# Output projection of both attentions in groups of four heads, as split fp32r products, and an earlier turn of the next x in the first attention

## The chip, the cores and the metric

The program runs on one core of one Trainium2 chip. The metric is the device time of one execution in microseconds (us), lower is better. Times of a kernel are medians of several executions; a profile is one further execution with its own time.

## The reference, cut to what matters

The input is `x` of 8 sentences of 512 tokens by 256 features, in fp32. Four stages follow each other, each with a residual:

```python
x = x + attn_a(layernorm(x))   # 16 heads of 64, linear distance bias, causal softmax, w_out 1024x256, b_out
x = x + ffn(layernorm(x))      # rms norm, gate, best 2 of 8 experts, swiglu, 256 -> 512 -> 256
x = x + attn_b(layernorm(x))   # 8 heads of 128, rotary q and k, causal softmax, w_ao 8x128x256
x = x + ffn(layernorm(x))      # the same weights again
# the end of attn_a:
out = jnp.einsum('bhij,bhjd->bhid', attn, v)          # per head
out = out.transpose(0, 2, 1, 3).reshape(b, n, 1024)
return out @ w_out + b_out
```

In both attentions the concatenated heads are 1024 wide, and the output projection is a product of 512 x 1024 by 1024 x 256 for each sentence.

## The kernel before, in words

The stages run one after the other: the first attention (A) to about 1005 us, the experts after it to 1272, the second attention (B) to 2110, its experts to the end. Each engine has one in-order queue of instructions written out by hand; engines wait for each other by semaphores alone. The order in a queue is therefore the order of the Python loops in `tensor`, `scalar`, `vector`, `gpsimd` and `sync` of each stage.

**Steps.** An attention has `NB` = 8 sentences `bt` of 8 steps `p`; u = 8 bt + p counts all 64. In A a step does two heads (`hl` = 0, 1; h = 2u + hl), in B one head. PE is TensorE: in a step of A it does, for each of its two heads, the scores of the head after next in four blocks of queries (`scores`, the largest first, L585 and L586), interleaved with the turn of this head's probabilities (`turn_p`, 128x128 transposes, L600), then half of a projection of Q or K of a later step (`proj_qk`, L531 to L533; in some steps `proj_v`), and at the end of the step `attend(u)` (L616): the two heads' outputs, 128 rows of 512 tokens, into PSUM bank 6. `heads(u)` on ScalarE (ACT) copies bank 6 to `OT[:, u % 8]`, so that `OT` holds the eight 128-row chunks of a sentence. B is alike with one head of 128 rows a step, a score block being L1344 and L1345, attend L1374, the projection with rope.

**The chain through a step.** After a score block, VectorE (DVE) adds the distance table and takes the row maximum (`maxima`, L917; L1691 in B); ScalarE takes the exponentials from it (`exps`, L759; L1506 in B) and the row sums; DVE inverts the sums (`invert`); GpSimd (POOL) scales the probabilities (`scale`, L1096); PE turns them; ScalarE copies them out (`copy_p`, L770). ScalarE also rounds Q and K to fp32r (L750, "casts"), DVE takes what the rounding lost (`low`, L893) and copies K to the other half of the partitions (`copy_k`, L902). Products that must be as exact as fp32 are made of three fp32r products, high x high, low x high and high x low. The projection of the heads was not among these: it was one product of fp32 operands.

**Projection before.** `outproj(bt, half)` (A: L626, its matmuls L638; B: L1394) projects a whole sentence, in two halves of 256 tokens each, both into bank 7: 2 blocks of 128 tokens by 8 chunks are 16 fp32 matmuls of 256 columns, which the profile shows as 32 records. In A both halves stand in step p = 0 of the next sentence, one behind each head's projections; in B both stand at the end of its step 0, before and after `proj`. DVE adds each half to the residual stream (`residual`, L932, L1704). The last sentence's two halves stand in the experts, one after the second expert slot's up projection (`up(1)`), one after `down(0)`.

**The next x.** In A, DVE takes the statistics of the next sentence's x in the first steps of p = 0 (`stats`, L861), POOL works out 1/deviation (`deviation`), DVE normalises four token blocks in p = 1 (`normal`, L878), PE turns x in two parts at the end of each head of p = 1 (`xpose`, L500, into bank 7), ScalarE rounds it (`x_high`, L740) and DVE takes the rest (`x_low`, L883). In B the same is done for the next sentence in steps 0 to 5, and x normalised by `normal` (L1667) with POOL's `rstd` (L1811).

**Gating.** After each sentence's projection the sentence is normalised again and gated in later steps of the next sentence (`gate_in`, `gate_high`, `gate_turn`, `gate_logits` L659, and lists by POOL). In B's step p = 1 ScalarE also weighs the experts' results for a later sentence (`weigh`, L1556).

**Loads.** SyncE (SP) issues them: the W1 weights of the experts, half of them (`W1_STAY` = 4 of 8) staying in SBUF from A and the rest loaded from DRAM before the experts start, the bias rows `BR` (L2322, L2324) that the first expert matmul (L2043) reads, `WO` for B during the experts, and at B's start x, and the rope table `tab` (L1938).

## Time and profile before

| | |
|---|---|
| median of 3 runs | 2409.39 us (2406.78 to 2412.99) |
| profiled execution, its own time | 2408.41 us |
| its span in the trace | 2406.5 us |
| mean granted clock of PE in the span, as a share of full speed | 0.967 |

The span is what the trace covers from the first to the last instruction; the 1.9 us between it and the execution's time lie before and after. In the rows further below, PE is the matmuls and PEld the weight loads of TensorE, DVE is VectorE, ACT ScalarE, POOL GpSimd, SP the queue of SyncE. A row's "(x...)" counts instructions; L12 is line 12 of the kernel; out<-in are the names of the buffers. "<-" in brackets names what ended an engine's idle time before the row and how long that was.

### The profile page before, as it was taken

To read this page: it belongs to the slowest core of one execution; us is meant where nothing else is said; L and a number is where in the kernel's file an instruction comes from. 1 tells how busy PE (TensorE), PEld (TensorE's weight loads), DVE (VectorE), ACT (ScalarE), POOL (GpSimd) and SP (SyncE) were. 2 spreads that over 40 slices of the span, in tenths; PEclk is the share of its full clock that TensorE was granted. 3 is DMA by queue.
4 is the path that set the end of the run, shared out by engine and by line. 5 is a ranking of instruction groups with operands and counts; after the bars stand their busy time and mean duration, and the time that the engine had idled before them with its cause. 6 is when DMAs were issued, how large, how long until landed. Compare 5 with 4: busy or idle time off the path is not lost.

```text
span 2406.5 us, 38394 instructions
## 1 busy us (share of the span) xinstructions
PE 2155.0 (90%) x11652; PEld 1728.6 (72%) x11652; DVE 1501.9 (62%) x4317; ACT 1453.3 (60%) x3769; POOL 1289.4 (54%) x1450
## 2 busy tenths in 40 slices
PE   6898989898989899898996899999999999889993
PEld 5576767676767777677885787777877778667782
DVE  6666666666666666555764666566566665646665
ACT  4676767676767676543442767667576666624443
POOL 3664454545555554466652556565656655446661
PEclk8999999999999999999997999999999999899996
DMA  3220000000000000323341001010010000422426
GB/s 121 97 106 27 1 27 1 27 1 21 8 18 11 10 10 21 157 84 83 109 132 55 18 19 45 10 36 27 18 45 10 18 19 1 198 53 80 156 88 234
DMA packets 55140, 132.34 MB, mean 55 GB/s; under 512 B 12256, under 2 KB 30208, under 8 KB 53920
## 3 DMA queue, kind: packets, MB, share of 16 engines
q1 hardware_dynamic: 37216, 92.58, 10.6%
q0 software_dynamic: 17728, 37.32, 5.5%
q8 instruction: 102, 1.67, 0.3%
q14 instruction: 94, 0.77, 0.1%
HBM read 81.51 MB, written 48.35 MB: 54 GB/s over the span
## 4 chain that ended last, share of the span: by engine, by line
PE 59%; ACT 13%; DVE 9%; POOL 9%; issue 6%; DMA 3%; SPq 0%; another core or an unknown queue 0%; ACTq 0%; POOLq 0%; DVEq 0%
PE bank L616 5%; PE bank L638 5%; PE bank L2073 4%; PE bank L600 4%; PE bank L1394 3%; ACT P L759 3%; PE bank L1374 3%; PE bank L585 2%; ACT P L1506 2%; PE bank L586 2%; PE bank L2048 2%; PE bank L2047 2%; PE bank L2049 2%; PE bank L1359 2%; POOL slotD L290 2%
## 5 line engine op out<-in xcount | busy, mean ns | idle before, releaser
L1096 POOL TENSOR_TENSOR P<-P,rc 128x128 f32<-128x128 f32 (+3 forms) x512 | 356.0, 727 | 391.7 <-DVE rc L925 386.4
L917 DVE CUSTOM_DVE_ANT_0 P<-bank,tab 128x512 f32<-128x512 f32 (+3 forms) x512 | 241.3, 485 | 123.4 <-PE bank L586 117.3
L759 ACT ACTIVATE P<-P,mn 128x128 f32<-128x128 f32 (+3 forms) x512 | 281.5, 552 | 43.8 <-DVE mn L917 40.8
L770 ACT COPY PT<-bank 128x512 f32<-128x512 f32 (+1 forms) x384 | 194.0, 516 | 130.2 <-PE bank L600 122.1
L1860 POOL TENSOR_TENSOR q<-rf,q 128x512 fp32r<-128x512 f32 x128 | 162.6, 1293 | 170.5 <-ACT q L1489 167.6
L1853 POOL TENSOR_TENSOR rf<-rp 128x512 f32<-128x512 f32 x128 | 163.6, 1279 | 166.9 <-DVE rp L1684 164.8
L600 PE MATMUL bank<-cst,P 128*128 128x128 f32 x1280 | 211.3, 280 | 36.3 <-ACT PT L770 19.2
L585 PE MATMUL bank<-q 128*128 128x512 f32 (+3 forms) x512 | 186.7, 375 | 50.0 <-DVE mn L917 28.3
L2277 POOL DMA_INDIRECT yD<-Yf,place x142 | 139.4, 982 | 136.0 <-ACT Yf L2137 124.2
L600 PEld LDWEIGHTS bank<-cst,P 128*128 128x128 f32 x1280 | 154.3, 143 | 68.9 <-POOL P L1096 25.2
L2123 ACT ACTIVATE sgf<-glf 128x256 f32<-128x256 f32 x142 | 59.3, 417 | 208.2 <-DVE glf L2194 208.2
L893 DVE TENSOR_TENSOR q<-bank,q 64x512 fp32r<-64x512 f32 x256 | 175.9, 687 | 8.6 <-ACT q L750 2.6
L308 POOL DMA_INDIRECT Gf<-hD,idx x142 | 138.9, 978 | 77.8 <-issue 40.7
L1506 ACT ACTIVATE P<-P,mn 128x128 f32<-128x128 f32 (+3 forms) x256 | 140.9, 553 | 47.7 <-DVE mn L1691 47.7
L1691 DVE CUSTOM_DVE_ANT_0 P<-bank,tab 128x512 f32<-128x512 f32 (+3 forms) x256 | 117.8, 485 | 72.8 <-PE bank L1345 71.7
L750 ACT CAST q<-bank 64x512 fp32r<-64x512 f32 x256 | 146.7, 573 | 13.6 <-PE bank L533 10.4
L616 PE MATMUL bank<-PT,V 128*64 128x512 f32 (+3 forms) x1024 | 154.0, 443 | 0.9 <-ACT PT L770 0.9
L586 PE MATMUL bank<-q 128*128 128x512 f32 (+3 forms) x512 | 154.9, 328 | 0.0
L1374 PE MATMUL bank<-PT,V 128*128 128x512 f32 (+3 forms) x512 | 152.8, 442 | 0.9 <-ACT PT L1526 0.9
L1526 ACT COPY PT<-bank 128x512 f32<-128x512 f32 (+1 forms) x192 | 94.4, 517 | 97.0 <-PE bank L1359 96.0
L1516 ACT ACTIVATE P<-P,rc 128x128 f32<-128x128 f32 (+3 forms) x256 | 123.0, 551 | 48.9 <-DVE rc L1699 48.6
L2073 PE MATMUL bank<-W2f,ATf 128*128 x568 | 149.5, 386 | 0.0
(230 smaller groups left out, 5989.2 us busy)
## 6 DMA issues: line engine op xcount, KB each, us to landing
hD<-hh SPq DMA_DIRECT2D x16, 512.0 KB, 2.6
W1lf<-w1lD SPq DMA_DIRECT2D x2, 4096.0 KB, 12.9
yg<-yD SPq DMA_DIRECT2D x14, 512.0 KB, 4.4
X<-in_x SPq DMA_DIRECT2D x8, 512.0 KB, 4.6
stage<-in_w SPq DMA_DIRECT2D x8, 512.0 KB, 3.6
w1hD<-W1A SPq DMA_DIRECT2D x8, 512.0 KB, 2.6
w1lD<-stage SPq DMA_DIRECT2D x8, 512.0 KB, 3.6
rD<-xn SPq DMA_DIRECT2D x8, 512.0 KB, 2.9
```

Source lines behind the costliest of these rows:

```text
L585: e.matmul(o, QS[:, k, hl, ts], KS[:, k, hl, 0:w], start=True, stop=False)
L586: i = e.matmul(o, QS[:, k, hl, ts], KL[:, k, hl, 0:w], start=False, stop=True)
L600: i = e.transpose(o[:, at:at + 128], P[:, h % 3, OFF[t] + cc * 128:OFF[t] + cc * 128 + 128], ident)
L616: i = e.matmul(bank[6][64 * hl:64 * hl + 64, cc * 128:512], V[:, g % 2, cc, col:col + 64], PT[:, hl, PTO[cc]:PTO[cc] + w], start=cc == 0, ...
L759: i = e.activation(ps, ps, ACT.Exp, bias=mn[:, pb, t:t + 1], scale=-1.0, accum_out=rs[:, pb, t:t + 1])
L770: e.copy(PT[:, h % 2, PTO[cs[0]]:PTO[cs[0]] + w], bank[4 + n % 2][:, 0:w]).then_inc(q.a_pt, 1)
L893: e.tensor_tensor(L, bank[j][own, :], H.bitcast(F32), ALU.subtract).then_inc(v_q, 1)
L917: e.tensor_tensor_reduce(out=P[:, pb, OFF[t]:OFF[t] + w], in0=score(h, t), in1=tab[:, 512 - w:512], scale=-SLOPES[h % 16], scalar=3e38, op ...
L1096: i = e.tensor_tensor(ps, ps, rc[:, h % 3, t:t + 1].broadcast_to([128, w]), ALU.mult)
L1374: i = e.matmul(bank[6][:, cc * 128:512], V[:, g % 2, cc, col:col + 128], PT[:, u % 2, PTO[cc]:PTO[cc] + w], start=cc == 0, stop=cc == TT - 1)
L1506: i = e.activation(ps, ps, ACT.Exp, bias=mn[:, pb, t:t + 1], scale=-1.0, accum_out=rs[:, pb, t:t + 1])
L2073: i = e.matmul(o, AT[:, k, kc], W2[:, ex, kc].rearrange("p x n -> p (x n)"), start=False, stop=kc == 1)
```

## The change

**Projection by parts.** `OT` holds four heads of 128 rows twice: what ScalarE's copy rounds to fp32r (`head_high`, in the place of `heads`) and what it lost, taken by DVE from the same bank (`head_low`, in each step but the first, behind the first maximum of the next step in A and behind the last of it in B). WO is split alike, by ScalarE (`wo_high`) and DVE (`wo_low`), in four pieces during u = 1, 2 of A and u = 2, 3 of B. `project` makes a group g of four chunks and one half of the tokens: 2 token blocks x 4 chunks x 3 products = 24 fp32r matmuls of 256 columns, into bank 6, which it shares with `attend`. It stands in every step with u % 4 = 0 from u = 4 on (p = 0 and p = 4): in A half 0 behind the projections of the first head and half 1 in the second head behind its second score block, in B half 0 behind `turn_p(u, 1)` and half 1 behind `turn_p(u, 2)`. Each half is added by DVE's `residual`, and attend of these steps waits for both. The last group stands in the experts as before.

**The next x in A.** From the second sentence on, statistics of the x after next are taken in step p = 7, 1/deviation too, x is normalised in the first head of p = 0, its first part turned at the end of p = 0's second head, its second at the end of p = 1's first. The first sentence stays as it was.

**Places.** `W1_STAY` is 2 instead of 4; two experts' high W1 (1 MB) load after the last scores of A. At B's start the third x and the raw WO (1 MB) are issued between the first fetch and the rope table. `BR` lies elsewhere in the first experts. Some semaphores are merged.

```diff
-W1_STAY = 4
+W1_STAY = 2
...
+        def wo_high(e, WOr, ph, n):
+            cs = slice(2 * n, 2 * n + 2)
+            e.wait_ge(d_wo, 16 * ph + 16)
+            e.copy(WO[:, cs], WOr[:, cs]).then_inc(a_whi, 1)
+
+        def wo_low(e, WOr, WOl, ph, n):
+            cs = slice(2 * n, 2 * n + 2)
+            e.wait_ge(a_whi, 16 * ph + 12 + n + 1)
+            e.tensor_tensor(WOl[:, cs], WOr[:, cs], WO[:, cs].bitcast(F32), ALU.subtract).then_inc(v_wlo, 1)
+
+        def project(e, q, WOl, OT, ph, g, half):
+            o, c0 = bank[6], g % 2 * 4
+            e.wait_ge(q.v_ol, 4 * g + 4)
+            e.wait_ge(v_wlo, 16 * ph + 16)
+            if half:
+                e.wait_ge(q.v_x1, 2 * g + 1)
+            for t2 in range(2):
+                t = half * 2 + t2
+                for n in range(4):
+                    rows = slice(t * 128, (t + 1) * 128)
+                    H, L = OT[:, n, rows], OT[:, 4 + n, rows]
+                    wh, wl = WO[:, c0 + n], WOl[:, c0 + n]
+                    y = o[:, t2 * 256:t2 * 256 + 256]
+                    e.matmul(y, H, wh, start=n == 0, stop=False)
+                    e.matmul(y, H, wl, start=False, stop=False)
+                    i = e.matmul(y, L, wh, start=False, stop=n == 3)
+            i.then_inc(q.m_y, 1)
+
+        def head_high(e, q, OT, u):
+            e.wait_ge(q.m_o, u + 1)
+            if u > 3:
+                e.wait_ge(q.m_y, 2 * (u // 4))
+            e.copy(OT[:, u % 4], bank[6][:]).then_inc(q.a_o, 1)
+
+        def head_low(e, q, OT, u):
+            e.wait_ge(q.a_o, u + 1)
+            e.tensor_tensor(OT[:, 4 + u % 4], bank[6][:], OT[:, u % 4].bitcast(F32), ALU.subtract).then_inc(q.v_ol, 1)
...
+                def x_half(bt, p, hl):
+                    kc = 2 * p + hl - (1 if bt else 2)
+                    return kc if kc in (0, 1) and bt + 1 < NB else None
...
                         if u:
-                            e.wait_ge(q.a_o, u)
+                            e.wait_ge(q.v_ol, u)
+                        if u > 3 and u % 4 == 0:
+                            e.wait_ge(q.v_x1, u // 2)
...
                                 scores(h + 2, 2)
+                                if u > 3 and u % 4 == 0 and hl:
+                                    outproj(u // 4 - 1, 1)
                                 turn_p(h, 1)
...
-                            if p == 1 and nx:
-                                xpose(bt + 1, hl)
-                            if p == 0 and bt:
-                                outproj(bt - 1, hl)
+                            if x_half(bt, p, hl) is not None:
+                                xpose(bt + 1, x_half(bt, p, hl))
+                            if u > 3 and u % 4 == 0 and hl == 0:
+                                outproj(u // 4 - 1, 0)
...
+                        elif bt + 1 < NB and at in (1, 2, 3, 4):
+                            normal(0, bt + 1, at - 1)
+                        if bt + 2 < NB:
+                            if at in (70, 71, 72, 73):
+                                stats(0, bt + 2, at - 70)
+                            elif at == 74:
+                                gather_stats(0, bt + 2)
...
                                     if t == 3:
                                         invert(h + 1)
+                                        if u and hl == 0:
+                                            head_low(e, q, OT, u - 1)
+                                    if u > 3 and u % 4 == 0 and hl and t == 2:
+                                        residual(u // 4 - 1, 1)
                                     between(u, 4 * hl + 3 - t)
...
+                            if u > 3 and u % 4 == 0 and hl == 0:
+                                residual(u // 4 - 1, 0)
                             if u + 2 < NU:
                                 low(u + 2, hl)
...
-                        if p == 0 and bt + 1 < NB:
-                            deviation(0, bt + 1)
+                        if u == 0:
+                            deviation(0, 1)
+                        if p == 7 and bt + 2 < NB:
+                            deviation(0, bt + 2)
...
                             turn_p(u, 1)
+                            if u > 3 and u % 4 == 0:
+                                outproj(u // 4 - 1, 0)
                             scores(u + 1, 1)
                             scores(u + 1, 0)
                             turn_p(u, 2)
...
-                        if p == 0 and bt:
-                            outproj(bt - 1, 0)
+                        if u > 3 and u % 4 == 0:
+                            outproj(u // 4 - 1, 1)
                         if u == 0:
                             proj(2)
                         if u + 3 < NU:
                             proj(u + 3)
-                        if p == 0 and bt:
-                            outproj(bt - 1, 1)
...
+                                if u and t == 3:
+                                    head_low(e, q, OT, u - 1)
                                 between(u, 3 - t)
+                                if u > 3 and u % 4 == 0 and t == 2:
+                                    residual(u // 4 - 1, 0)
...
+                        if u > 3 and u % 4 == 0:
+                            residual(u // 4 - 1, 1)
                         between(u, 4)
-                        if p == 0 and bt:
-                            residual(bt - 1, 0)
...
-                    outproj(BL, 0)
+                    outproj(2 * BL + 1, 0)
...
+                    head_low(e, q, OT, NU - 1)
                     x_low(0)
                     x_low(1)
                     act(0)
                     act(1)
-                    residual(BL, 0)
+                    residual(2 * BL + 1, 0)
```

## Rows read from the trace of the kernel before

**Rows 1.** The profile's first part: busy time, share of the span, instructions.
```profile
PE 2155.0 (90%) x11652; PEld 1728.6 (72%) x11652; DVE 1501.9 (62%) x4317; ACT 1453.3 (60%) x3769; POOL 1289.4 (54%) x1450
```

**Rows 2.** Stretches of A, attend to attend: length, busy times, PEclk, DMA, GB/s.
```profile
284.13:307.88 23.75, 23.75 (x130) 19.74 (x129) 10.06 (x34) 11.52 (x31) 14.32 (x18) 1.00 0.01 1
307.88:322.14 14.26, 11.32 (x73) 8.43 (x72) 10.87 (x33) 8.36 (x23) 5.63 (x9) 1.00 0.01 1
322.14:339.11 16.97, 14.44 (x78) 11.29 (x77) 11.88 (x36) 11.60 (x32) 9.40 (x16) 0.90 0.00 1
...
353.53:366.88 13.35, 12.27 (x85) 9.97 (x84) 9.51 (x27) 11.14 (x29) 6.99 (x11) 1.00 0.24 79
...
sum 121.87, PE 112.54 PEld 88.47 DVE 79.04 ACT 85.67 POOL 62.25; mean PE 14.07 PEld 11.06 DVE 9.88 ACT 10.71 POOL 7.78
```

**Rows 3.** The chain that ended last, in A and at the experts' start.
```profile
346.05 2.18 ACT P L759 x8
...
365.27 1.68 PE bank L659 x16
...
1012.77 6.92 PE bank L638 x32
```

**Rows 4.** Timeline of PE in A, steps 1 and 2 of sentence 2.
```profile
319.46 0.39 PE L585 MATMUL bank<-q 128*128 128x256 f32 x1 [2.15 <-DVE mn L917]
...
320.14 0.48 PE L531 MATMUL bank<-xTh,Wh 128*128 128x512 f32 x1
...
321.61 0.60 PE L500 MATMUL bank<-cst,xn 128*128 128x128 f32 x4
322.14 2.38 PE L616 MATMUL bank<-PT,V 128*64 128x512 f32 x16
327.05 0.47 PE L585 MATMUL bank<-q 128*128 128x512 f32 x1 [2.53 <-DVE q L902]
```

**Rows 5.** A stretch of step 2 in A, columns as in rows 2.
```profile
328.00:332.00 4.00, 4.00 (x19) 3.63 (x18) 2.92 (x12) 2.35 (x6) 3.51 (x7) 0.57 0.02 4
```

**Rows 6.** Stretches of B, attend to attend: steps 5, 0, the sum.
```profile
1672.96:1690.72 17.76, 14.92 (x76) 11.71 (x75) 11.12 (x26) 13.02 (x33) 10.77 (x12) 1.00 0.00 0
...
1708.73:1731.50 22.77, 22.07 (x107) 18.53 (x106) 11.21 (x30) 10.12 (x26) 14.84 (x14) 1.00 0.01 1
sum 100.45, PE 94.25 PEld 77.05 DVE 63.14 ACT 67.86 POOL 60.99; mean PE 11.78 PEld 9.63 DVE 7.89 ACT 8.48 POOL 7.62
```

**Rows 7.** Timeline of PE in B, a score block.
```profile
1635.43 0.28 PE L1344 MATMUL bank<-q 128*128 128x256 f32 x1
1635.55 0.28 PE L1345 MATMUL bank<-q 128*128 128x256 f32 x1
```

**Rows 8.** Timeline of ACT in A, step 2.
```profile
323.39 1.17 ACT L750 CAST q<-bank 64x512 fp32r<-64x512 f32 x2
```

**Rows 9.** Timeline of DVE in A, step 2.
```profile
325.19 0.69 DVE L883 TENSOR_TENSOR xTl<-bank,xTh 128x512 fp32r<-128x512 f32 x1 [2.39 <-ACT xTh L740]
...
325.92 0.87 DVE L902 CAST q<-q 64x512 fp32r<-64x512 f32 x2
```

**Rows 10.** Timeline of DVE in B, step 0.
```profile
1722.27 0.74 DVE L1667 TENSOR_SCALAR xn<-X,mv,rstd 128x256 f32<-128x256 f32 x2 [7.88 <-POOL rstd L1811]
```

**Rows 11.** Timeline of ACT in B, step 1.
```profile
1644.61 3.29 ACT L1556 ACTIVATE yg<-yg,w 128x256 f32<-128x256 f32 x8
```

**Rows 12.** Timeline of SP, before the experts and at B's start.
```profile
998.95 0.34 SPq L2322 DMA_DIRECT2D BRf<-bD  x1
...
1276.62 0.43 SPq L1938 DMA_DIRECT2D tab<-in_c_rope  x1
```

**Rows 13.** Timeline of PE, the first expert matmuls.
```profile
1007.78 0.79 PE L2043 MATMUL bank<-BRf,on 128*128 128x512 f32 x1 [0.69 <-issue]
```

**Rows 14.** Timeline of DVE at B's start.
```profile
1295.86 0.69 DVE L1682 TENSOR_TENSOR rp<-bank,tab 128x512 f32<-128x512 f32 x1 [8.87 <-PE bank L1299]
```

More of the change, by code:

```diff
@@ L1387, in outproj @@
                                 e.wait_ge(r_st, 9)
-                        e.wait_ge(q.a_o, 8 * bt + 8)
-                        if bt == 0 and half == 0:
-                            e.wait_ge(d_wo, 32)
-                        for t2 in range(2):
-                            t = half * 2 + t2
-                            for ch in range(8):
-                                i = e.matmul(bank[7][:, t2 * 256:t2 * 256 + 256], OT[:, ch, t * 128:(t + 1) * 128],
-                                             WO[:, ch], start=ch == 0, stop=ch == 7)
-                        i.then_inc(q.m_y, 1)
-                    def gate_turn(bt, kc):
-                        e.wait_ge(q.a_h, bt + 1)
-                        if kc == 0:
-                            e.wait_ge(q.v_x1, 2 * bt + 2)
                         else:
@@ L1602, in scalar @@
                             gate_in(bt - 1)
+                        if u in (2, 3):
+                            for n in range(2):
+                                wo_high(e, WOr, 1, 2 * u - 4 + n)
                         if p == 3 and bt:
@@ L1796, in vector @@
                             rope(u + 3, 1)
-                        if p == 0 and bt:
-                            residual(bt - 1, 1)
+                        if u in (2, 3):
+                            for n in range(2):
+                                wo_low(e, WOr, WOl, 1, 2 * u - 4 + n)
                         between(u, 5)
@@ L2181, in vector @@
                 def vector(e, late):
-                    residual, stats, gather_stats, normal, top = late
+                    residual, stats, gather_stats, normal, top, OT = late
                     def x_low(a):
```

198 lines of the change are left out of this document (99 added, 99 removed).

## Prediction

> **What bounds the kernel now.** I read four views. The page's first part shows PE busy 90% of the span and no other engine above 62% [rows 1], so the question is where PE pauses and what fills its time. The stretches of one sentence of the first attention (A), from one attend to the next, show eight steps u = 8 bt + p that differ widely [rows 2]: step p = 0 takes 23.75 us and PE never pauses in it; steps 1 and 2 take 14.26 and 16.97 with PE busy 11.32 and 14.44. The chain shows why step 0 is long: one half of the projection is 6.92 us of PE [rows 3], two halves 13.8, which leaves 9.9 for the plain step. Steps 1 and 2 pause because DVE is late: the third score of step 1 waits 2.15 us for a maximum, the first of step 2 waits 2.53 us for DVE's copy of K [rows 4], and in step 2 the granted clock falls to 0.90 (0.57 in 328 to 332, between the two levels 1.2 and 2.4 GHz), after pauses of PE, which costs 4 x (1 - 0.57) = 1.7 us [rows 2, 5]. The second attention (B) is tighter: its sentence takes 100.45 us with PE busy 94.25, step 0 alone 22.77 [rows 6].
>
> **The projection itself.** Removed per half: 16 fp32 matmuls (32 records), 6.92 us [rows 3], in two half-groups now 24 fp32r matmuls each of 256 columns. The trace has fp32r matmuls of 256 columns with a stationary operand of their own in B's scores: successive starts are 0.12 us apart [rows 7]. So 24 x 0.12 = 2.9 us per half-group. Bounds: 0.107 (256 columns at half of a 0.216 us record of the old form, 6.92/32) gives 2.6; 0.23, were each as long as a record of 512 columns, gives 5.5. I take 2.9, from the same shape. Per sentence PE then has 4 x 2.9 = 11.6 instead of 13.8: only 2.2 us less. The rest must come from pauses.
>
> **Attention A, sentences 1 to 6, step by step.** Half of the projection leaves step 0 for step 4.
> *Step 0*: PE work 9.9 + 5.8 + 0.44 for the x turn that comes here (0.53 from the turn's start to attend's [rows 4]) = 16.2. At its end ScalarE needs for the second head exps (2.2), the casts of Q (1.17) and x_high (0.6, from the casts' end to x_low's start), DVE then x_low (0.69) and the copy of K (0.87) [rows 3, 8, 9], and the next step's first score waits for that copy: 5.5 after the last copy of P (some 0.4), against PE's own projection, turn and attend of 1.4 + 0.44 + 2.3 [rows 4]. So 5.9 - 4.1 = 1.8 of waiting remains, the old one of step 2 [rows 4] a step sooner. 23.75 becomes 18.0: -5.7.
> *Step 1*: the four normals leave it, but the second x turn's x_low stands on DVE between the two heads, behind ScalarE's exps, casts and x_high; the next head's maximum is late by some 2.5, like the 2.15 of now. PE 9.9 + 0.44 + 2.5 = 12.85: -1.4.
> *Step 2*: its first wait is gone, PE work 12.7; whether the clock still falls I can't read, so I count half of the 1.7: 13.6, -3.4. Bounds 12.7 and 14.4.
> *Step 4*: 9.9 + 5.8, the gate's turn 0.44 and logits 1.7 [rows 3] = 17.8 against 13.35 [rows 2]: +4.45; its old pause for ScalarE is filled.
> *head_low* (128 x 512 out of PSUM on DVE, the same form as x_low, 0.69 [rows 9]) comes once in each of 126 steps, behind the first maximum, waiting for ScalarE's copy of the head; behind it queue the other three maxima, and for them exps. It costs nothing where PE's new work or gate_in on ScalarE covers it (steps 0, 3, 4), and about 0.6 in steps 5, 6, 7, where exps wait for maxima; step 7 also gets the stats of the next x. +1.75. Bounds per step: 0 and 0.69.
> Sum: -5.7 - 1.4 - 3.4 + 4.45 + 1.75 = -4.3 a sentence. I count it for the last sentence too, where no x is turned: 7 x -4.3 = -30. The first sentence only gains work: 5.8 of projection in step 4, of which some 3 falls into pauses, and eight splits of WO of 0.6 to 0.7 on ScalarE and DVE, a third of it seen: +4.5 (bounds 0 and 11).
>
> **The experts' starts.** Two projections of 6.92 become 2.9 and stand on the chain there [rows 3]: -8.0; head_low of the last head stands ahead of the first x_low: +0.6. So -7.4, twice.
>
> **Attention B, sentence.** *Step 0*: DVE's normals start at 1722.27, after 7.88 us of waiting for POOL's rstd [rows 10]. The long projection covered that wait; now it is the bound: four normals at 0.37 [rows 10] and residual 1 (0.69) follow, 2.2 us, and with 0.6 for head_low in step 7 attend starts at 1725.1 instead of 1731.5: -6.4, say -6.3. *Step 1*: DVE's ropes and stats no longer hide behind the second half; the maximum comes late, by something under the 2.15 of A [rows 4]: +1.7. *Step 2*: in step 1 ScalarE runs weigh, 3.29 us [rows 11], ahead of the copy of the head; with ScalarE late, the head's copy and then PE's last turn slip: +2.45 (sentences 1 to 5 alone). *Step 4*: +5.85 of PE; *step 5*: DVE was 2.84 us late there (17.76 with PE busy 14.92 [rows 6]), and half of it is absorbed: -1.6. *Steps 3 and 7*: +0.7. Sum +2.8 a sentence; five of these, +0.3 for the sixth, -2 for the last (no normals), +4.5 for the first as in A: +17.
>
> **Edits at nothing.** The 1 MB of W1 that now loads after the last scores goes out ahead of the bias rows, whose issue is at 998.95; the first expert matmul starts 8.8 us later [rows 12, 13]. Were that cover gone, it would cost its transfer. The rope table queues behind X and WO (1.5 MB more); it is issued at 1276.62, its first reader starts at 1295.86 [rows 12, 14], 19 us. Bank 7 loses two users, so x turns and gate turns wait for less.
>
> **Sum.** A: -30 + 4.5 - 7.4 = -33. B: +17 - 7.4 = +10. Together -23 against the profiled run's own 2408.4 us (span 2406.5): 2385; the median shown is 1 us higher, so I say 2386. What this measurement can tell from no change is about 0.3%, 7 us.
>
> **Rivals.** *A deeper gain*: ScalarE keeps up, and the waits at the end of step 0 and in step 1, with the slow clock, all go: 1.8 + 2.5 + 0.8 in six sentences, -31: 2355. For it: only the order of the queues makes these waits; against: x_high stands behind exps and casts in both. *B gives all back*: its step 4 is absorbed nowhere (+1.6), ScalarE's delay of step 2 goes on into step 3 (+1.5) and head_low shows in two more steps (+0.8): +3.9 in six sentences, +23: 2409, no change. For it: PE is busy 94% there, and all four engines wait for each other in turn. *Slower, by bank 6*: heads and projection share one bank now, and each half-group must be taken out by DVE's residual before the next half or the next attend may write. If PE has nothing else to do just then, it stands still for 2 x 0.69 in each of 30 groups: +41, 2427. It decides from 1.0 us a group (23 + 7 = 30 us). For it: DVE takes its work in order, and the copies of K and Q stand between. Against it: three scores and a turn, 1.4 us, lie between the halves, so I counted nothing.
>
> The Trainium skill (Perfetto Trace Analysis, Matmuls) says that independent matmul groups should rotate through different PSUM banks, so that one is evacuated while the next is computed. By that rule the change, which moves the projection out of bank 7 into the heads' own bank, would be the slower rival; no row of the kernel before shows the two in one bank.
>
> **How the numbers follow.** The forecast's own range, from the bounds of the clock, of the step sums and of half the head_lows, is 2368 to 2401, chance 0.52; the deeper gain 0.17; B gives all back 0.16; slower 0.15. So faster by over 0.3%: 0.69, within: 0.16, slower: 0.15. To leave out no more than 2 in 10 the range reaches from the deeper gain to half way to the slower rival: 2350 to 2416, with 5 us below the deeper gain for its own size.
>
> **What would show it.** In the changed profile: 24 records of 0.12 us a half-group; A's step 0 near 18 us, step 4 near 18, a sentence near 121.9 - 4.3 = 117.6 [rows 2]; PE still waiting for the copy of K at the start of step 1; B's sentence near 103, its step 0 near 16.5 with PE waiting for residual 1. Wrong would make it: a record of 0.2 us or more, PE pauses around each residual, or DVE over 75% busy.

## The result, and the profile after

| | before | after |
|---|---|---|
| median of 10 runs, taken in turn | 2410.5 us (2406.8 to 2418.0) | 2429.9 us (2423.3 to 2438.7) |
| ratio, 95% interval | | 1.0077 (1.0060 to 1.0095) |
| profiled execution, its own time | 2408.41 us | 2430.19 us |
| span, mean granted clock | 2406.5 us, 0.967 | 2428.3 us, 0.959 |

The changed kernel is slower by 0.8%, where 1% faster was forecast. Split by the starts of the first attend and the ends of the last one of each attention, the 21.8 us between the two spans lie here:

| stage | before | after | measured | forecast |
|---|---|---|---|---|
| A, with the start of the kernel | 1005.2 | 1015.4 | +10.2 | -25.5 |
| experts after A | 321.1 | 312.3 | -8.8 | -7.4 |
| B | 783.5 | 807.8 | +24.3 | +17 |
| experts after B | 296.7 | 292.7 | -4.0 | -7.4 |

The first part of the page of the changed kernel answers to [rows 1]: PE has 8 us less to do, DVE 87 us more, and PE stands idle 30 us longer.

```profile
PE 2146.6 (88%) x12164; PEld 1730.3 (71%) x12164; DVE 1588.8 (65%) x4485; ACT 1456.7 (60%) x3777; POOL 1284.6 (53%) x1450
```

The stretches of sentence 6 of A after the change, from one attend to the next, with the columns of [rows 2]: steps 0, 1, 2, 4, 5 and the sum.

```profile
787.88:803.99 16.11, 16.11 (x118) 13.83 (x117) 13.56 (x32) 9.27 (x24) 10.71 (x14) 1.00 0.02 2
803.99:820.73 16.74, 12.10 (x70) 8.91 (x69) 10.24 (x31) 11.86 (x32) 8.57 (x12) 0.91 0.02 2
820.73:834.21 13.48, 13.07 (x77) 9.97 (x76) 11.09 (x35) 10.05 (x28) 9.25 (x15) 0.99 0.00 0
...
848.64:866.43 17.79, 17.79 (x134) 15.71 (x133) 10.62 (x30) 11.27 (x29) 6.98 (x11) 1.00 0.08 31
866.43:880.68 14.25, 11.93 (x76) 8.89 (x75) 11.33 (x47) 9.75 (x27) 6.39 (x9) 1.00 0.00 1
...
sum 118.70, PE 110.17 PEld 87.53 DVE 83.85 ACT 85.55 POOL 61.36; mean PE 13.77 PEld 10.94 DVE 10.48 ACT 10.69 POOL 7.67
```

This is the shortest of sentences 1 to 6, 3.2 us below [rows 2]. In steps 0 and 4 PE is busy throughout. Step 1 is where the pauses now stand, and with them the low clock (the lower of the two levels, 1.2 of 2.4 GHz), here a mean of 0.91. Before, the low clock stood in step 1 of two sentences and in step 2 of two others. PE's timeline there shows the same two waits as [rows 4], for DVE's copy of K and for a maximum, both within one step:

```profile
808.56 0.47 PE L646 MATMUL bank<-q 128*128 128x512 f32 x1 [2.20 <-DVE q L948]
...
817.09 0.38 PE L646 MATMUL bank<-q 128*128 128x256 f32 x1 [2.44 <-DVE mn L963]
```

The other sentences of A are longer: 119.5, 127.0, 119.2, 126.6 and 122.5 us for sentences 1 to 5 (before 121.5 to 123.1). Two things are added to them. In sentences 2, 4 and 5 the clock falls in steps 5 and 6, here in sentence 5:

```profile
743.59:759.26 15.67, 13.35 (x76) 10.13 (x75) 11.49 (x47) 11.06 (x30) 6.39 (x9) 0.90 0.01 2
759.26:774.23 14.97, 14.84 (x77) 10.47 (x76) 8.10 (x27) 9.21 (x26) 5.51 (x8) 0.87 0.00 0
```

Before, these steps took 13.25 and 13.12 in that sentence, at full clock; one step 5 of the six had the low clock then too (sentence 3, 14.84 us). What grew ahead of the fall is a pause of PE in step 5. The first fence is PE's timeline of the kernel before, in a step 5 at full clock; the second is that of the changed kernel, in the step shown above.

```profile
864.48 0.39 PE L585 MATMUL bank<-q 128*128 128x256 f32 x1 [1.16 <-DVE mn L917]
...
865.53 0.33 PE L600 MATMUL bank<-cst,P 128*128 128x128 f32 x1 [0.38 <-ACT PT L770]
```

```profile
753.72 0.39 PE L646 MATMUL bank<-q 128*128 128x256 f32 x1 [1.60 <-DVE mn L963]
...
755.06 0.33 PE L661 MATMUL bank<-cst,P 128*128 128x128 f32 x1 [0.67 <-ACT PT L817]
```

The other addition is a stall in steps 0 and 1 of sentences 2 and 4 of A, and in step 1 of sentence 2 of B. The stretches of step 1 (sentence 2) and step 0 (sentence 4) of A, then of the step in B; without a stall these take 16.7, 16.1 and 15.4 us:

```profile
310.26:329.93 19.67, 13.54 (x68) 10.42 (x68) 11.80 (x36) 12.83 (x36) 7.42 (x10) 0.83 0.01 1
538.71:557.91 19.20, 16.17 (x117) 13.82 (x116) 12.74 (x31) 8.04 (x20) 12.92 (x17) 1.00 0.02 1
...
1532.66:1561.53 28.87, 16.25 (x66) 12.40 (x67) 10.56 (x31) 12.16 (x31) 11.95 (x14) 0.76 0.01 1
```

In the timelines of POOL, PE, ACT and DVE in that step of B ("remote" stands where the profile finds nothing on this core that released the instruction):

```profile
1538.22 1.09 POOL L295 DMA_INDIRECT slotD<-cst,dI  x1 [0.17 <-issue]
...
1539.53 0.41 PE L1425 MATMUL bank<-cst,P 128*128 128x128 f32 x2
...
1542.31 0.39 PE L1385 MATMUL bank<-WhB,xTl 128*128 128x512 f32 x1
1553.91 0.80 PE L1383 MATMUL bank<-WhB,xTh 128*128 128x512 f32 x1 [11.21 <-ACT V L1551]
...
1551.96 0.37 ACT L1582 COPY PT<-bank 128x256 f32<-128x256 f32 x1 [7.82 <-remote]
...
1551.92 0.42 DVE L1747 CUSTOM_DVE_ANT_0 P<-bank,tab 128x256 f32<-128x256 f32 x1 [11.84 <-remote]
```

PE's turn was done at about 1539.9, and ACT's copy of it starts at 1551.96; the scores that DVE's maximum reads were done by 1539.5, and the maximum starts at 1551.92. By this profile PE's signals reached the others 12 us late, and PE then waited for them. Four scatters of token numbers by POOL (`put_ids`, small transfers to places given by a list) go out just there. The kernel before has one such stall, in the same step of B: 18.19 us against 13.38. In A it has none, though its scatters stand at the same places of POOL's order (every step 0 of sentences 1 to 6 takes 23.75).

In B the stretches of sentence 5, steps 0, 1, 2, 4, 5 and the sum, with the columns of [rows 6]:

```profile
1834.44:1850.69 16.25, 14.35 (x91) 12.00 (x90) 8.71 (x26) 7.28 (x19) 11.26 (x11) 1.00 0.01 2
1850.69:1866.04 15.35, 13.94 (x66) 10.90 (x67) 8.83 (x27) 10.11 (x26) 10.95 (x13) 1.00 0.02 1
1866.04:1875.73 9.69, 8.36 (x43) 6.50 (x42) 8.10 (x20) 9.11 (x23) 5.21 (x5) 1.00 0.00 0
...
1885.00:1902.29 17.29, 16.23 (x112) 14.44 (x111) 8.98 (x35) 8.85 (x22) 7.96 (x6) 1.00 0.18 63
1902.29:1918.50 16.21, 14.81 (x75) 11.79 (x74) 9.54 (x24) 12.10 (x29) 10.43 (x12) 1.00 0.01 1
...
sum 102.06, PE 93.36 PEld 76.49 DVE 66.79 ACT 67.73 POOL 60.80; mean PE 11.67 PEld 9.56 DVE 8.35 ACT 8.47 POOL 7.60
```

Against [rows 6] PE has 0.9 us less to do in the sentence, and it takes 1.6 us longer. Its step 0 is now set by DVE's normals, which wait for POOL's rstd as in [rows 10] and end with the second residual just ahead of attend at 1850.69:

```profile
1848.36 0.74 DVE L1723 TENSOR_SCALAR xn<-X,mv,rstd 128x256 f32<-128x256 f32 x2 [4.68 <-POOL rstd L1875]
...
1849.86 0.68 DVE L1761 TENSOR_TENSOR X<-bank,X 128x512 f32<-128x512 f32 x1
```

The first sentences have no x or projection to gain from: A's takes 111.2 us (before 101.9), B's 88.5 (before 77.1).

### The profile page after: what moved, and what is told of

Read it like the earlier page. It is cut to its first block and busy times, and to the rows that moved or that the text cites. A ratio compares the mean times of both kernels' runs of the same rounds, so it can differ in the third digit from the quotient of the medians.

```text
span 2428.3 us, 39674 instructions
## 1 busy us (share of the span) xinstructions
PE 2146.6 (88%) x12164; PEld 1730.3 (71%) x12164; DVE 1588.8 (65%) x4485; ACT 1456.7 (60%) x3777; POOL 1284.6 (53%) x1450
## 5 line engine op out<-in xcount | busy, mean ns | idle before, releaser
L963 DVE CUSTOM_DVE_ANT_0 P<-bank,tab 128x512 f32<-128x512 f32 (+3 forms) x512 | 237.9, 483 | 121.7 <-PE bank L647 113.6
L646 PE MATMUL bank<-q 128*128 128x512 f32 (+3 forms) x512 | 187.6, 377 | 62.9 <-DVE mn L963 36.8
L679 PE MATMUL bank<-PT,V 128*64 128x512 f32 (+3 forms) x1024 | 161.6, 460 | 4.4 <-ACT PT L817 4.4
L646 PEld LDWEIGHTS bank<-q 128*128 128x128 f32 x512 | 99.6, 195 | 86.1 <-DVE mn L963 46.0
L797 ACT CAST q<-bank 64x512 fp32r<-64x512 f32 x256 | 146.5, 572 | 13.5 <-PE bank L594 10.3
L464 PE MATMUL bank<-WO,OT 128*128 128x256 f32 x512 | 147.2, 287 | 5.7 <-DVE OT L479 5.7
```

What stands on the lines that cost most here:

```text
L464: e.matmul(y, H, wh, start=n == 0, stop=False)
L646: e.matmul(o, QS[:, k, hl, ts], KS[:, k, hl, 0:w], start=True, stop=False)
L963: e.tensor_tensor_reduce(out=P[:, pb, OFF[t]:OFF[t] + w], in0=score(h, t), in1=tab[:, 512 - w:512], scale=-SLOPES[h % 16], scalar=3e38, op ...
```

## The experiments

All ratios are to the kernel before, run in turn with it on the same chip. A row of a window in what follows is always a stretch from attend to attend.

**Which of the copies on DVE.** In A, `x_low` goes behind the copy of K, at the end of steps 0 and 1:

```diff
-                            if x_half(bt, p, hl) is not None:
+                            if bt == 0 and x_half(bt, p, hl) is not None:
                                 x_low(bt + 1, x_half(bt, p, hl))
...
                             copy_k(u + 2)
+                        if bt and p < 2 and nx:
+                            x_low(bt + 1, p)
```

> In A, from the second sentence on, VectorE's x_low is moved behind copy_k at the end of steps p = 0 and p = 1; nothing else differs from the changed kernel. Theory: x_low, which waits for ScalarE's x_high, stands ahead of the copy of K and of the next head's first maximum and so makes both waits of step 1 (2.2 and 2.4 us); without them step 1 falls from 16.9 us to about 12.5 and, as the pauses go, the granted clock falls less often: some 30 us less, 2400 (2393 to 2408). Rival: ScalarE's own exponentials and casts are late anyway, the waits stay with other names and step 1 stays above 15.5: 2424 to 2432.

Measured: 1.0001 (0.9981 to 1.0020), so 18 us better than the change. Steps 1 and 5 of sentence 3:

```profile
439.06:451.09 12.03, 10.70 (x70) 8.07 (x69) 9.81 (x31) 10.88 (x30) 8.50 (x12) 1.00 0.02 2
...
497.31:513.90 16.59, 14.71 (x76) 11.31 (x75) 11.32 (x47) 11.16 (x30) 6.21 (x9) 0.80 0.01 2
```

Step 1 fell from 16.9 to 12.0: both waits were due to `x_low` standing ahead of the copy and the maximum. That is shown. Two things took part of it back in this trace. Step 5 of the same sentence rose from 14.23 to 16.59, at a clock of 0.80; over all of A, the time at the low clock rose from 62.9 to 78.5 us. And the stalls grew: steps 0 and 1 take 20.93 and 21.03 in sentence 2 and 21.04 and 14.32 in sentence 4, some 21 us more than in the other sentences, where the changed kernel lost 8.8.

**head_low behind the last maximum**, on top of that edit:

```diff
                                     if t == 3:
                                         invert(h + 1)
-                                        if u and hl == 0:
-                                            head_low(e, q, OT, u - 1)
+                                    if u and hl == 0 and t == 0:
+                                        head_low(e, q, OT, u - 1)
```

> As the run with x_low moved late, and head_low in A stands behind the last of the first head's four maxima instead of behind the first. Theory: in A's steps 5 and 7 head_low holds the maxima back (14.26 and 13.63 us, against 13.26 and 13.05 without head_low), and the pause in step 5 is what brings the slow clock there (up to 16.6); with it moved steps 5 and 7 come to 13.3 and 13.1 and the time falls by 15 to 25 us from 2416, ratio to the kernel before 0.990 to 0.994. Rival: the copies of Q and K behind it are then late by the same 0.69, or the clock falls at other pauses: ratio 0.998 to 1.002.

Measured: 0.9962 (0.9948 to 0.9976). Steps 1 and 5 of sentence 3:

```profile
434.15:445.92 11.77, 10.72 (x70) 8.08 (x69) 9.50 (x31) 10.89 (x30) 8.49 (x12) 1.00 0.02 2
...
493.51:506.77 13.26, 11.66 (x75) 8.85 (x75) 10.37 (x46) 9.76 (x27) 6.24 (x9) 1.00 0.01 2
```

Step 5 is back at its length of before, 13.25 or 13.26 in all six sentences, where 14.25 stood at full clock: the place of one DVE instruction of 0.69 us, ahead of three maxima, had cost that 1.0 us. In this trace no step 5 has the low clock, and A as a whole has 32.6 us of it (28.7 before the change). But the order of step 5 decides only how often the low clock comes. With WO's split on POOL, below, step 5 is as in the changed kernel and at full clock in all six sentences; in the best kernel, below, it is as in this run and has the low clock in two. Step 5 of sentence 5 in these two:

```profile
743.80:758.06 14.26, 11.94 (x76) 8.90 (x75) 11.34 (x47) 9.76 (x27) 6.40 (x9) 1.00 0.01 1
...
722.54:737.47 14.93, 13.34 (x75) 10.31 (x74) 11.09 (x47) 11.04 (x30) 6.45 (x9) 0.88 0.00 1
```

Over the traces of all kernels told of here, the low clock falls into step 5 in 30 of 54 sentences with `head_low` ahead of the maxima (PE's pause 1.60 us), in 5 of 18 with it behind them (1.46 us), and in 1 of 12 where there is none (1.16 us; the kernel before and the next run). So the move makes the low clock rarer and doesn't end it. The gain over the run before, 9 us, was smaller than expected. The stalls don't explain that: steps 0 and 1 of sentence 2 take 21.41 and 21.04, much as there. The two traces show more than the medians, since the execution traced there lay 9 us above its kernel's median and the one here 4 us below.

**No head_low at all.** This kernel leaves out the heads' low parts; the third product takes the rounded heads a second time, so that PE's work stays the same:

```diff
-            e.wait_ge(q.v_ol, 4 * g + 4)
+            e.wait_ge(q.a_o, 4 * g + 4)
...
-                    i = e.matmul(y, L, wh, start=False, stop=n == 3)
+                    i = e.matmul(y, H, wh, start=False, stop=n == 3)
...
-                                        if u and hl == 0:
-                                            head_low(e, q, OT, u - 1)
```

> VectorE's head_low is left out and the third product uses the rounded heads a second time in its place, so TensorE's work is the same and the projection lacks the heads' low parts. Theory: head_low is mostly hidden; it shows where maxima or attend wait for it (0.5 us at B's steps 0 and 4, 0.4 to 1 us in A's steps 5 and 7, 0.7 in the experts): 15 to 25 us less, 2405 to 2415. Rival: each of its 126 copies of 0.69 us lies on the path: 87 us less, 2343.

Measured: 0.9940 (0.9922 to 0.9959), 33 us better than the change, more than expected, but far less than the 87 us of the 128 instructions (0.68 each) that leave DVE, or the 64 us by which its busy time falls. Step 5 of sentence 3 again stands at its old length and at full clock:

```profile
495.58:508.83 13.25, 11.66 (x75) 8.86 (x74) 10.36 (x45) 9.74 (x27) 6.45 (x9) 1.00 0.01 2
```

In B, step 0 takes 15.9 and step 5 15.6 without it, 0.3 and 0.6 less: this is what `head_low` costs there. Some of the 33 us is in the stalls (the step of 28.87 in B takes 24.14), so it isn't the price of `head_low` alone.

**The split of WO on POOL** instead of DVE, and one step later, in both attentions:

```diff
-                            if u in (1, 2):
-                                wo_low(e, WOr, WOl, 0, 2 * u + hl - 2)
...
+                        if u in (2, 3):
+                            for n in range(2):
+                                wo_low(e, WOr, WOl, 0, 2 * u - 4 + n)
```

> The low parts of WO are made by GpSimd in place of VectorE, in both attentions, nothing else. Theory: on VectorE each pair holds the next maximum back by some 2.5 us in B's steps 3 and 4 of the first sentence and by some 1 to 2 us in A's steps 1 and 2: 6 to 9 us less, 2422. Rival: the steps of the first sentence are long for the projection's own work, or GpSimd is then late with the scaling and the rope: no change, 2427 to 2433.

Measured: 1.0063 (1.0042 to 1.0085), which overlaps with the interval of the change. The traces are clearer. On DVE, in step 3 of B's first sentence after the change, two pieces stand ahead of the next maximum:

```profile
1359.96 1.99 DVE L448 TENSOR_TENSOR WOl<-WOr,WO 128x512 fp32r<-128x512 f32 x2 [0.52 <-ACT WO L443]
1361.87 0.68 DVE L1747 CUSTOM_DVE_ANT_0 P<-bank,tab 128x512 f32<-128x512 f32 x1
```

With POOL doing it, steps 3 and 4 of that sentence are:

```profile
1351.05:1365.98 14.93, 10.58 (x43) 8.61 (x42) 9.15 (x22) 8.94 (x24) 9.63 (x9) 0.77 0.00 1
1365.98:1384.00 18.02, 15.38 (x91) 13.71 (x90) 8.08 (x19) 8.19 (x22) 7.64 (x7) 0.91 0.00 0
```

Step 3 was 16.87, so 1.9 us are gained, but step 4 was 16.52 and loses 1.5. In A the first sentence shrinks from 111.2 to 107.2. In the other traces with the split on DVE that sentence takes 110.1 to 111.8, so the split, by its engine or its place, was a cause of the first sentence's loss in A; in B the delay only goes elsewhere.

**B as before**, with the change in A alone:

```diff
-                        if u > 3 and u % 4 == 0:
-                            outproj(u // 4 - 1, 1)
+                        if p == 0 and bt:
+                            outproj(bt - 1, 0)
...
+                        if p == 0 and bt:
+                            outproj(bt - 1, 1)
```

(with `OT`, WO and the residuals in their old form there)

> In B the projection is made as in the kernel before (a whole sentence at step 0, fp32, bank 7, no head_low, no split of WO), A and the first experts stay as in the changed kernel. Theory: the loss sits in B (807.8 us against 783.5 by the profiles, less 4 in its experts): 20 us less, 2410, the time of before. Rival: the loss sits in A, whose gain of 30 us never came, and B only moves waits about: 2425 to 2432.

Measured: 1.0008 (0.9989 to 1.0027), 17 us better than the change. B takes 784.0 us again (783.5 before), its experts 294.4 instead of 292.7. So by the traces the change costs 24 us in B and gives back 2 behind it, by the medians 17 in all: shown by taking it out.

**The next x as before**, with the projection by parts:

```diff
-                    kc = 2 * p + hl - (1 if bt else 2)
+                    kc = 2 * p + hl - 2
...
+                        if bt + 1 < NB:
                             if at in (0, 1, 2, 3):
-                                stats(0, 1, at)
+                                stats(0, bt + 1, at)
```

> The projection by parts is kept in both attentions, and in A the next x is taken as in the kernel before (statistics at step 0, normalised in step 1, both turns in step 1). Theory: the early turn of x gained nothing, its two waits only moved from steps 1 and 2 to step 1 twice; then step 1 falls to about 14.3, step 2 rises to about 15 to 16.7, and the time stays at that of the changed kernel: ratio 1.004 to 1.010. Rival: the move is what costs A its gain: ratio 0.995 to 1.002; or it is worth what was forecast (4 to 5 us a sentence): 1.016 and more.

Measured: 1.0151 (1.0136 to 1.0166), 18 us worse than the change: against my expectation, the earlier x does gain. Steps 1 and 2 of sentence 3:

```profile
441.09:459.60 18.51, 12.92 (x73) 9.58 (x72) 13.45 (x34) 12.44 (x35) 10.11 (x13) 0.91 0.02 1
459.60:474.69 15.09, 12.94 (x77) 9.77 (x77) 11.33 (x36) 10.65 (x29) 9.26 (x15) 1.00 0.00 1
```

This run tells what the projection by parts alone does to a sentence of A: step 0 -8.1 (15.67 against 23.75), step 1 +4.3, step 2 -1.6, step 4 +4.4, step 5 +1.0 and the low clock on top. What the shorter step 0 gives, steps 1 and 4 take back: step 4 because half of the projection now stands there, step 1 because PE waits there for DVE, 2.92 us for the normalised x and 2.67 for a maximum, where it had waited 0.79 and 2.15 before the change:

```profile
450.32 0.66 PE L561 MATMUL bank<-cst,xn 128*128 128x128 f32 x4 [2.92 <-DVE xn L924]
...
455.34 0.39 PE L646 MATMUL bank<-q 128*128 128x256 f32 x1 [2.67 <-DVE mn L963]
```

The long projection had been the time in which DVE caught up.

**The best of these**: `x_low` and `head_low` as above, WO's split on POOL in A, and B as before.

> As the run with head_low moved, WO's low parts in A made by GpSimd, and B with the projection of the kernel before. If the gains of A and of the old B add: 17 us less from B, 2 to 4 from WO, ratio to the kernel before 0.981 to 0.987. Rival: what A gains is given back by the clock or in the stalls later: ratio 0.992 to 1.000.

Measured: 0.9850 (0.9822 to 0.9878), 2379.3 us: faster than both kernels, as expected. A takes 925.6 us (944.4 before), the experts after it 313.9 (321.1). The stalls of A are still there, in sentence 2 (step 0 18.91, step 1 19.94, where others have 16.7 and 11.8) and in sentence 4 (21.39 and 13.25), so some 17 us lie there yet, and the low clock still comes in step 5 of two sentences (15.16 and 14.93).

**The stalls.** The first idea was that they belong to a place in PE's own stream of instructions, counted in records. To shift it, 64 fp32 matmuls of 8 columns were added ahead of the attention. A load of PE's instructions appears, by its count, as one packet of 16384 bytes, and the 64 (128 matmul records and 128 weight loads) make one packet more, 108 for 107. So in another kernel 32 were added, half a packet; there the idea was that a stall comes where such a load is late:

```diff
                     keep_warm(e, idT[:, 0], 24)
+                    for _ in range(64):
+                        e.matmul(bank[5][:, 0:8], idT[:, 0], idT[:, 0, 0:8], start=True, stop=True)
```

> 64 more fp32 matmuls of 8 columns (128 records of TensorE) stand at the very start of TensorE's queue, nothing else differs from the changed kernel. In all profiles of its kind so far TensorE's signals come late by 3 to 12 us at the same counts of its records: about 1500 and 2918 (step 0 of sentences 2 and 4 of A) and 7975 (steps 1 and 2 of sentence 2 of B, there also where B is of the old form). Theory: these stalls belong to the place in TensorE's own instruction stream; then with 128 records more they come some 128 records, about a step, earlier in the work, and their sizes may change. Rival: they belong to the work of that step (its data, or the scattered ids of GpSimd that begin there): then they stay in step 0 of sentences 2 and 4 and in step 1 of sentence 2 of B. The time is 2435 to 2445 either way.

> As the run with 64 matmuls more at the start of TensorE's queue, but 32: the profiles list TensorE's own instruction loads as packets of 16384 bytes, which is 256 instructions by their rate, and the 64 matmuls with their weight loads were 256 records, one whole packet, so that the stalls' place against these packets was the same. 32 are half a packet. Theory: the stalls in step 0 of sentences 2 and 4 of A and step 1 of sentence 2 of B come where such a load is late; then they move by up to half a packet, some 11 us, or go: steps 0 of sentences 2 and 4 are 16.1 again and others are longer. Rival: they belong to the work of the step and stay (step 0 above 18, B's step 1 above 22). Time by the first 10 us less than with 64, and up to 17 us less again if the stalls go: 2430 to 2455.

Measured: 2460.1 us in a single run beside 2418.8 with 64 (only the places of the stalls are read from it), 1.0099 (1.0071 to 1.0127) with 32. With 64, step 0 of sentence 2 of A still has its stall, which speaks against the first idea:

```profile
312.77:333.05 20.28, 16.92 (x118) 13.76 (x117) 12.20 (x29) 7.88 (x19) 13.83 (x17) 0.99 0.02 1
```

and so have the steps in sentence 4 and in B (20.83 and 29.00). With 32, steps 0 and 1 of sentence 2 of A:

```profile
302.15:318.25 16.10, 16.10 (x117) 13.82 (x116) 13.88 (x32) 9.27 (x24) 10.86 (x14) 1.00 0.02 2
318.25:345.37 27.12, 13.80 (x70) 10.30 (x69) 9.00 (x30) 10.58 (x28) 7.96 (x12) 0.75 0.00 0
```

Step 0 is free and step 1 worse, the stall of sentence 4 is gone (16.1) and one in sentence 3 has come (19.25); in B the step that took 28.87 takes 15.36, and the step behind it 13.14 instead of 7.9. In these two traces a whole packet leaves the places, half a packet moves them. Next the scatters were moved, from steps 7 and 0 of POOL's order to steps 2 and 3 (in the trace they then go out during PE's steps 3 and 4):

```diff
-                        if p == 7 and bt and bt + 1 < NB:
-                            for n in range(4):
-                                put_ids(e, 0, bt - 1, n)
-                        if p == 0 and bt > 1:
-                            for n in range(4, 8):
+                        if p in (2, 3) and bt > 1:
+                            for n in range(4 * p - 8, 4 * p - 4):
                                 put_ids(e, 0, bt - 2, n)
```

> GpSimd's eight scatters of ids in each sentence are moved from steps 7 and 0 to steps 2 and 3 of the next sentence, in both attentions, nothing else differs from the changed kernel. Theory: the scatters, which fall into the steps with the stalls, bring them (their small transfers hold up the loads of instructions): without them step 0 of sentences 2 and 4 of A is 16.1, and B's step 1 in sentence 2 is 15.4: 15 to 20 us less than the changed kernel, ratio 0.999 to 1.002. Rival: the stalls stay where they are, or the scatters bring others in steps 2 and 3: ratio 1.005 to 1.012.

Measured: 1.0087 (1.0058 to 1.0116), no gain. Step 0 of sentence 2 of A takes 16.10 now; its step 4 is

```profile
353.79:386.96 33.17, 21.32 (x133) 18.61 (x133) 10.67 (x30) 10.54 (x27) 10.87 (x15) 0.81 0.45 35
```

The old places are free, and a larger stall stands in step 4 (17.78 before the scatters came there), in B in step 5 of sentence 2 (24.50 against 16.2). In A the stall has gone to where the scatters are, in B to the step behind them; sentence 4 of A has none now. The same move on the best kernel:

> The best kernel so far (A with x_low and head_low late and WO's low parts on GpSimd, B as before the change) with the scatters moved as in the run with the ids moved. Theory: another 10 to 15 us, ratio to the kernel before 0.978 to 0.982. Rival: no gain, or a loss because the scatters now stand between GpSimd's scalings: 0.984 to 0.990.

Measured: 0.9921 (0.9901 to 0.9942), worse than the best kernel without it. A last idea was that the first scatters of a program are the slow ones. Eight were issued early, in step 2 of sentence 1, each waiting for the one before:

```diff
+                        if u == 10:
+                            early_ids(e, 0, wI)
```

> Eight scatters more of the same form as GpSimd's scatters of ids (128 words of 4 bytes to DRAM, to a place that nobody reads) at step 2 of sentence 1 of each attention, one after the other, ahead of the first true ones (end of sentence 1); nothing else differs from the changed kernel. Theory: the stall comes with the first scatters of a stage: then it stands in steps 2 to 4 of sentence 1 and step 0 of A's sentence 2 is 16.1, B's step 1 of sentence 2 is 15.4. Rival: each group of scatters may bring one, as TensorE's queue stands just then: the stalls in sentence 2 stay, with or without another in sentence 1. The time is that of the changed kernel within 15 us.

Measured: 2573.0 us in a single run beside 2412.1; the price is POOL's waiting, in the groups by line of that kernel (16 scatters, 118.6 us of idle time ahead of them):

```profile
L293 POOL DMA_INDIRECT wD<-cst,wI x16 | 15.7, 982 | 119.0 <-DMA wD<-cst,wI 118.6 <-issue 0.3
```

The steps of sentence 2 still took 21.02 and 23.13, and 25.86 in B. That idea falls.

## Why the prediction was wrong

**Right, by its steps.** The projection's records: 24 of them in 2.85 us (2.9 forecast), the first and the last of a half-group and the turn behind it being

```profile
798.12 0.28 PE L464 MATMUL bank<-WO,OT 128*128 128x256 f32 x1
...
800.84 0.28 PE L466 MATMUL bank<-WO,OT 128*128 128x256 f32 x1
800.97 0.60 PE L661 MATMUL bank<-cst,P 128*128 128x128 f32 x4
```

Step 4 of A (17.8 forecast, 17.79) and the plain length of its step 0 (16.2, 16.11); in B steps 0 (16.5, 16.25), 1 (+1.7, +2.0), 4 (+5.85, +6.0) and 5 (-1.6, -1.6), with normals and residual setting step 0 as forecast; the experts after A (-7.4, -8.8). The three fp32r products save PE 2.4 us of a sentence of 120, four half-groups of 2.85 us against two halves of 6.92 [rows 3] (2.2 forecast). The edits counted at nothing were free: `BR` is issued at 1011.18 and the first expert matmul starts 7.2 us later, 8.8 in [rows 12, 13]; the rope table's first reader starts 8.85 us after DVE fell idle, waiting for PE as in [rows 14].

```profile
1018.38 0.50 PE L2112 MATMUL bank<-BRf,on 128*128 128x512 f32 x1 [0.71 <-issue]
...
1297.35 0.69 DVE L1738 TENSOR_TENSOR rp<-bank,tab 128x512 f32<-128x512 f32 x1 [8.85 <-PE bank L1365]
```

**Wrong.** The sum said -23 and the spans say +21.8; the 45 us between them are 36 in A, 7 in B, 3 in B's experts and -1 in those after A.

*Sentences 1 to 6 of A, 27.7 us.* (1) *Steps 0 to 2 and the clock.* The wait for the copy of K was booked in step 0 at 1.8 and falls into step 1 at 2.20; the wait for the maximum was forecast at 2.5 and is 2.44. What failed is the sentence that counts half of the clock's 1.7 us in step 2 and nothing in step 1: with both waits in one step, the clock falls there, and PE's work in it takes 12.10 us where 10.70 stand at full clock (`x_low` behind the copy of K). Steps 0 to 2 take 46.3 where 44.45 stood. The 1.7 itself was misread: it is what one stretch of matmuls lost [rows 5], but in the kernel before steps 1 and 2 together take 30.9 us in the two sentences without the low clock and 30.9 to 31.2 in the four with it, so that the pauses behind it took up all but 0.3. That the 1.4 us of now would come back in full is therefore not shown. (2) *head_low in steps 5 to 7 at 0.6 each.* At full clock its sum was right: 1.0 in step 5 (14.25 against 13.25), nothing in step 6, 0.9 in step 7 of the five sentences that take statistics. What the term left out is the clock: in three of six sentences the longer pause of step 5 is followed by the low clock through step 6, which has few pauses to take it up, 3.2 us each time, 9.7 in all. `head_low` behind the last maximum brings step 5 back to 13.25, and the low clock comes there less often; why it comes in one sentence and not in the next stays open. (3) *The stalls* in steps 0 and 1 of sentences 2 and 4, 8.8 us, stood in no term at all. Added up over the six sentences: 6.4 because an undisturbed one takes 118.7 and not 117.6, 9.7 for the low clock in steps 5 and 6, 8.8 for the stalls, and 2.8 in the other steps, step 7 above all.

*The last sentence of A* was counted like the others, -4.3, and gained 2.2: it has no x to turn, so that steps 1 and 2 had nothing to give (11.3 and 13.8 us, before 11.2 and 13.9).

*First sentences.* The terms of 4.5 were mis-sized: 10.4 in A (with 1.1 at the start) and 11.3 in B. "A third of it seen" took the splits as spread work; they stand in pairs, two of DVE being 1.99 us and a wait of 0.52 for ACT, ahead of a maximum for which PE waits 1.95. In A, the split on POOL and a step later took at least 2.9 us of it away; in B it took nothing away, so there the split's place isn't the whole cause, and the rest stays open.

*B, 7 us in sum.* Its sentences 1 to 5 came out at the forecast's sum, +14, but by two errors that cancel, which is luck: without the stall a sentence costs -0.2 to 1.6 and not 2.8 (steps 3 and 7 lose nothing, step 2 1.8 and not 2.45, in sentences 3 to 5 alone), while the stall in sentence 2 grew from 4.8 to 13.5 us. The first sentence is 6.8 over its term. The sixth, +2.6 against +0.3, has 1.6 of it in a step 5 at the low clock (17.80 at 0.90, where others take 16.2).

*The experts after B*, -4.0 against -7.4: their first projection starts 10.0 us behind the end of attention B, before the change 5.7. PE waits 2.16 us for the experts' first inputs to land, and the matmuls between run at the low clock, 0.63 us a record where it was 0.40. This took back 4.3 of the 8 us that the shorter projections gave, and stood in no term.

**The rivals.** *A deeper gain* supposed that the waits of steps 0 and 1 go by themselves. They didn't, but with `x_low` behind the copy of K they did, at once. *B gives all back* named the right stage, but B lost 24 us and A lost too, so its time, no change, was not it either. *Slower, by bank 6* had the right sign and nearly the right time, 2427, for a small part of the reason. The groups by line of PE (idle time just before, and what ended it) show the price of the shared bank: B's attend waits 8.3 us for residuals, A's, L679, for none. (The projections' 5.7 us are waits for `head_low`, thus for an operand.)

```profile
L679 PE MATMUL bank<-PT,V 128*64 128x512 f32 (+3 forms) x1024 | 161.6, 460 | 4.4 <-ACT PT L817 4.4
L1442 PE MATMUL bank<-PT,V 128*128 128x512 f32 (+3 forms) x512 | 150.9, 438 | 9.3 <-DVE X L1761 8.3 <-ACT PT L1582 0.9
L464 PE MATMUL bank<-WO,OT 128*128 128x256 f32 x512 | 147.2, 287 | 5.7 <-DVE OT L479 5.7
```

That is 8.3 us in 30 groups, 1.4 in each of six of them (step 0 of sentences 1 to 6 of B, where the normals stand ahead of the residual), and not 41, since, as was argued against the rival, other work of PE lies between the halves. The rule of the Trainium skill (Perfetto Trace Analysis, Matmuls), that independent groups should rotate through different PSUM banks, agrees with the trace in its direction: in the kernel before, with bank 7 for the projection alone, B's second halves waited 3.5 us for the residual in all, and attend not at all.

**What stays open.** The stalls' mechanism. Shown, in one trace each, is that PE's signals come up to 12 us late with no releaser on this core, that the places move with the scatters, and that they move with half a packet of PE's instructions and not with a whole one. The Trainium skill (Runtime: NRT & Kernel Launch, Instruction fetch mechanics) says that engines fetch instructions in blocks of 16 KiB, 256 instructions, mostly hidden; the packets of 16384 bytes agree with it, and nearly all of the changed kernel's 107 such loads show no stall beside them. That a load and the scatters hinder each other and so make the stalls is a reading of the two shifts, not shown, and one thing speaks against it: loads right behind scatters do take longer, but the longest of A and B, 3.2 to 4.0 us where 1.1 is usual (at 687.1, 794.8 and 1861.0), stand in steps without a stall, and those in the stalled steps took 1.7 to 2.9. Why only a few sentences are hit isn't explained.

## What to carry to other kernels

A long run of work on the engine that sets the time is also the cover under which others catch up, here DVE: before cutting it in two, list what each other engine does under it, and put first in its queue what the next step waits for. Here two places in DVE's order, a rounding remainder behind the copy and the heads' remainder behind the last maximum, turned +0.8% into -0.4%, and leaving the change out where it had no slack (B), with WO's split on POOL in A, into -1.5%. A forecast by steps should give each pause of PE that grows ahead of dense work the price of the low clock behind it, from a row that has it, and a chance: here 3.2 us in about half of the sentences. Where other pauses follow, they can take the price up (0.3 us of 1.7 was left).

## What was not expected of the hardware

- Pauses of PE of 1.60 and 0.67 us in a step of 14 to 16 us were followed by the low clock in three sentences and by full clock in three others, with the same pauses (sentences 5 and 6). Over the traces, the same step 5 has the low clock in none of six sentences (WO's split on POOL) up to all six (`x_low` behind the copy of K).
- Scatters of 128 numbers that POOL issues without waiting take 1 us each of its time; waited for one by one they took 7.4 us each (118.6 us in 16 waits).
- The late signals of PE: up to 12 us, in a few steps out of 128, moved but not removed by shifting instructions or scatters.
